# Softmax attention: VectorE adds the causal mask to the scores in PSUM, in place of mask matmuls

## The chip, the cores and the metric

One core of a Trainium2 chip runs the whole program. The metric is the device time of one execution in microseconds (us). The core's engines run side by side, each through its own queue in order, and meet at semaphores: TensorE (PE, with its weight loads as PEld), VectorE (DVE), ScalarE (ACT), GpSimd (POOL) and SyncE (SP), which issues the DMAs.

## The reference: what is computed

The program is a stack of six layers on x of shape (2, 1024, 128). The change touches the fifth, a causal softmax attention with 16 heads of 64 on the layer-normed x, whose result is added to x:

```python
scores = jnp.einsum('bhqd,bhkd->bhqk', Q, K)
causal = jnp.triu(jnp.ones((S, S), dtype=bool), k=1)
scores = jnp.where(causal, -jnp.inf, scores) / sqrt(DK)
attn = jax.nn.softmax(scores, axis=-1)
out = jnp.einsum('bhqk,bhkd->bhqd', attn, V)
out = out.transpose(0, 2, 1, 3).reshape(B, S, H * DK)
return jnp.einsum('bsh,dh->bsd', out, W_o)
```

Q and K carry a rotary embedding, and the kernel has put the factor 1/8 of the root into Q's rotary tables. The other layers are two ternary feed-forward layers, a decay attention and two expert layers; they are not changed.

## The kernel before, in words

The attention layer runs over 8 pairs of heads, and in each pair over 2 batches. I call one batch of one pair a **half**; there are 16. A half has 8 **steps**, numbered 0 to 7 here, one for each tile of 128 queries, in the order 7, 0, 6, 1, 5, 2, 4, 3 of `ORDER`: even steps are large (8, 7, 6, 5 key tiles), odd steps small (1, 2, 3, 4 key tiles). In a step both heads of the pair are handled together. Everything is written out by hand: each engine has its own loop over the steps, and within it a fixed order, so an instruction that waits holds up all that stands behind it on its engine.

What one step n does, engine by engine, with the lines of the profile:

- **PE**: the scores of both heads, q times k (line 1120), the two heads side by side on the upper and lower 64 rows of the array; then the mask matmuls (line 1125); then the product with V of step n-3 (line 1157) and the spreading of its inverse sums (line 1161); the transposes of the probabilities of step n-2, head 0 (line 1139); a **job** (a projection for the next half at lines 1098 or 1103, or the output mix of the last half at line 1170); and the transposes of step n-2, head 1.
- **DVE**: the row maxima of step n (line 1292, one for each head, in a large step; line 1297, both heads in one, in a small step); in small steps the work on the job of the step before (lines 1275 and 1276 for the rotary embedding, line 1266 for the mix); the inverse sums of step n-1; the odd transposed blocks of step n-2 copied from PSUM (line 1207); the scaling of a head's output (line 1306); in small steps at the end the work on this step's own job.
- **ACT**: the exponentials of step n (line 1230), which need the row maximum; the even transposed blocks copied from PSUM and the spread inverses (line 1212). In a large step the order is exponential of head 0, first even block, spread, exponential of head 1, second even block.

There are two PSUM buffers for transposed blocks, one filled for ACT, one for DVE. So the transposes of head 1 in a large step wait until ACT has copied the block of head 0, and ACT copies it only after the exponential of head 0 of the newer step. A projection's PSUM bank is handed on the same way: the next job waits on PE until DVE or ACT has emptied it (`projection_copied`).

The mask of -1e30 above the diagonal concerns only the last key tile of a step. Before the change it is accumulated by PE: 4 bf16 matmuls a step, two parts by two heads, each 64 rows deep, of 128 and of 64 columns, with `mask_l` (a half identity) and `mask_r` (half of the mask). The last of each head signals `score_done`.

Of the kernel before, what the change touches and what calls it, by code (L numbers as in the profile page):

```python
# [5 lines left out]
ALU = mybir.AluOpType  # L6
# [3 lines left out]
BF16 = mybir.dt.bfloat16  # L10
# [3 lines left out]
P = 128  # L14
# [76 lines left out]
def load_phase(nc, s, d):  # L91

    with ExitStack() as ctx:
        loaded = nc.alloc_semaphore(name="loaded")
        block = ctx.enter_context(nc.Block())

        @block.sync
        def _(sp):
            sp.dma_start(s.x[:, :, :], d["x"].rearrange("b (n p) c -> p (b n) c", p=P)).then_inc(loaded, 16)
            sp.dma_start(s.ident[:, :], d["eye"]).then_inc(loaded, 16)  # L100
            sp.dma_start(s.w_fc[:, :], d["w_fc"]).then_inc(loaded, 16)
            sp.dma_start(s.w_proj[:, :, :], d["w_proj"].rearrange("(n p) c -> p n c", p=P)).then_inc(loaded, 16)
            sp.dma_start(s.ffn_ln[:, :, :], d["ffn_ln"]).then_inc(loaded, 16)
            sp.dma_start(s.gate_w[:, :], d["gate_w"]).then_inc(s.other_loaded, 16)
            sp.dma_start(s.gate_b[:, :], d["gate_b"]).then_inc(s.other_loaded, 16)
            sp.dma_start(s.expert_b2[:, :], d["expert_b2"]).then_inc(s.other_loaded, 16)
            sp.dma_start(s.mask_f[:, :, :], d["causal"]).then_inc(s.other_loaded, 16)
            sp.dma_start(s.rope[:, :, :], d["rope"]).then_inc(s.tables_loaded, 16)
            for to, name in ((s.maa[:, :], "maa"), (s.maa_w1[:, :, :], "maa_w1"), (s.maa_w2[:, :, :], "maa_w2"),
                             (s.mix_w[:, :, :], "mix_w"), (s.decay_w2[:, :], "decay_w2"),  # L110
                             (s.decay_w_out[:, :], "decay_w_out"), (s.same_head[:, :], "same_head"), (s.head_mean[:, :], "head_mean"),
                             (s.head_of[:, :], "head_of"), (s.rest_holds_f[:, :], "rest_holds")):
                sp.dma_start(to, d[name]).then_inc(s.other_loaded, 16)
            for e in range(2):
                sp.dma_start(s.raw[:, e, :], d["experts"][e, :, :]).then_inc(s.raw_loaded[e], 16)
            sp.wait_ge(loaded, 16 * 5)

        @block.vector
        def _(dve):
            dve.memset(s.xT[:, :, :], 0.0)  # L120


def masks_phase(nc, s):

    with ExitStack() as ctx:
        block = ctx.enter_context(nc.Block())

        @block.vector
        def _(dve):
            dve.wait_ge(s.other_loaded, 16 * 14)  # L130
            dve.tensor_copy(s.mask_l[:, :, :], s.mask_f[:, 0:2, :])
            dve.tensor_copy(s.mask_r[:, :, :], s.mask_f[:, 2:4, :])
            dve.tensor_copy(s.rest_holds[:, :], s.rest_holds_f[:, :])


# [764 lines left out]
def softmax_attention_phase(nc, s, d, tag):  # L900

    PAIRS, DK = 8, 64
    TB = T // P
    ORDER = [7, 0, 6, 1, 5, 2, 4, 3]
    STEPS = [(b, i) for b in range(B) for i in ORDER]
    N = len(STEPS)
# [15 lines left out]
    with ExitStack() as ctx:  # L922
        def sem(name):
            return nc.alloc_semaphore(name=f"{tag}_{name}")
# [10 lines left out]
        q, k = sb("q", [P, B, T]), sb("k", [P, B, T])  # L935
# [7 lines left out]
        score = ps("score", [P, 4 * 512])  # L943
# [4 lines left out]
        x_rounded, x_split, w_rounded, w_split = sem("x_rounded"), sem("x_split"), sem("w_rounded"), sem("w_split")  # L948
        projection_copied, proj_done, v_done = sem("projection_copied"), sem("proj_done"), sem("v_done")
        rope_step, rope_done = sem("rope_step"), sem("rope_done")  # L950
        score_done, max_done, exp_done = sem("score_done"), sem("max_done"), sem("exp_done")
        inverse_done = sem("inverse_done")
        turned_done, copied, pv_done = sem("turned_done"), [sem("even_copied"), sem("odd_copied")], sem("pv_done")
        spread_copied, head_copied, mixed_done = sem("spread_copied"), sem("head_copied"), sem("mixed_done")
# [2 lines left out]
        OWN = (slice(0, DK), slice(DK, P))  # L957

        def large(n):
            return STEPS[n][1] >= 4  # L960

        def score_at(n, head):
            return head * (1024 if large(n) else 512)
# [121 lines left out]
        def _(pe):  # L1085
# [21 lines left out]
            def scores(p, n):  # L1107
                b, i = STEPS[n]
                if n % PHASE == 0:
                    pe.wait_ge(rope_done, p * (2 * NU) + (b * NU + NU))  # L1110
                if large(n):
                    pe.wait_ge(exp_done, p * (2 * N) + (2 * n + EXP0))
                else:
                    pe.wait_ge(exp_done, p * (2 * N) + (2 * n - 1 + EXP0))
                cols = P * (i + 1)
                for at in range(0, cols, 512):
                    upto = min(at + 512, cols)
                    for head in range(2):
                        base = score_at(n, head)
                        pe.matmul(score[:, base + at:base + upto], q[OWN[head], b, P * i:P * i + P], k[OWN[head], b, at:upto],  # L1120
                                  start=True, stop=(upto < cols), skip_group_check=True)
                for part in range(2):
                    for head in range(2):
                        lo = score_at(n, head) + P * i + DK * part
                        mm = pe.matmul(score[:, lo:lo + P - DK * part], s.mask_l[OWN[head], part, :],  # L1125
                                       s.mask_r[OWN[head], part, DK * part:P], start=False, stop=(part == 1),
                                       skip_group_check=True)
                        if part == 1:
                            mm.then_inc(score_done, 1)

            def turn(p, n, of_head):
# [129 lines left out]
        def _(dve):  # L1261
# [16 lines left out]
            def take_job(p, before, n):  # L1278
                if has_job(p, n):
# [3 lines left out]
                    elif kind == "mix":  # L1283
                        add_mixed(*mixes(p, before, n), number)

            def row_max(p, n, heads):
                cols = P * (STEPS[n][1] + 1)
                if len(heads) == 1:
                    head, = heads
                    at = score_at(n, head)  # L1290
                    dve.wait_ge(score_done, p * (2 * N) + (2 * n + head + 1))
                    dve.tensor_reduce(neg_max[:, n, head:head + 1], score[:, at:at + cols], AX_X, ALU.max, negate=True)\  # L1292
                       .then_inc(max_done, 1)
                else:
                    both = score[:, 0:1024].rearrange("p (h c) -> p h c", h=2)[:, :, 0:cols]
                    dve.wait_ge(score_done, p * (2 * N) + (2 * n + 2))
                    dve.tensor_reduce(neg_max[:, n, :], both, AX_X, ALU.max, negate=True).then_inc(max_done, 2)

            def invert(p, n):
# [20 lines left out]
            def steps(p, before):  # L1320
                for n in iterations(p):
                    turns, m_turn = lagging(p, before, n, TURN_LAG)
                    odds = [z for z in QUADS[m_turn] if z[0] % 2 == 1] if m_turn is not None else []
                    pair, m = lagging(p, before, n, PV_LAG)
                    done, last = lagging(p, before, n, 1)
                    if p is not None:
                        for heads in ((0,), (1,)) if large(n) else ((0, 1),):
                            row_max(p, n, heads)
                    if p is not None and not large(n):
                        take_job(p, before, n - 1)  # L1330
                    if last is not None:
                        invert(done, last)
                    copy_quad(dve, dve.tensor_copy, turns, m_turn, odds[:1])
                    if m is not None:
                        scale_head(pair, m)
                    copy_quad(dve, dve.tensor_copy, turns, m_turn, odds[1:])
                    if p is not None and not large(n):
                        take_job(p, before, n)
                if p is None:
                    for g in range(2):  # L1340
                        add_mixed(before, 1, g)

            pairs(dve, steps)


# [477 lines left out]
def layout_more(np, i):  # L1823
# [14 lines left out]
    c = np.concatenate([cos, cos, one] * 2)  # L1838
# [4 lines left out]
    for n, w in enumerate((wq, wk, wv)):  # L1843
        attn_in[:8, :, n] = w.reshape(8, 128, 128).transpose(0, 2, 1)
    attn_out = i["L1_attn_W_o"].reshape(128, 8, 128).transpose(1, 2, 0)
    halves = np.stack([np.eye(128, dtype=np.float32), np.triu(np.full((128, 128), -1e30, np.float32), 1)]).reshape(2, 2, 64, 128)
    causal = np.concatenate([halves.transpose(2, 0, 1, 3).reshape(64, 4, 128)] * 2)

    vec = lambda name: i["L0_attn_" + name].reshape(128)
    maa = np.stack([vec("time_maa_" + f) for f in "wkvrgx"] + [vec("time_decay"), vec("ln_w"), vec("ln_b")], axis=1)  # L1850
# [8 lines left out]
    head = np.arange(128) // 8  # L1859
# [26 lines left out]
def program(nc, d, out):  # L1886
    with ExitStack() as ctx:
        def sb(name, shape, dt=F32):
            return ctx.enter_context(nc.sbuf_tensor(name, shape, dt))

        s = Store()
# [5 lines left out]
        s.gate_b = sb("gate_b", [P, 15])  # L1897
        s.expert_b2 = sb("expert_b2", [P, D])
        s.rope = sb("rope", [P, 4, T])
        s.mask_f = sb("mask_f", [P, 4, P])  # L1900
        s.mask_l, s.mask_r = sb("mask_l", [P, 2, P], BF16), sb("mask_r", [P, 2, P], BF16)
        s.norm_semaphores = [ctx.enter_context(nc.semaphore(f"norm_{name}"))
                             for name in ("stats_step", "std_done", "normed_done", "turned_done")]
        s.raw = sb("raw", [P, 2, 2 + 512])
# [64 lines left out]
```

## Time and profile before

| what | value |
|---|---|
| median of 3 runs | 1456.59 us (1456.16 to 1461.1) |
| the profiled execution, its time | 1462.4 us |
| its span, from the first to the last instruction | 1460.4 us |
| mean granted TensorE clock | 0.945 of full speed |
| PE busy over the span | 1271.5 us (87%) |
| DVE, ACT, POOL busy | 1024.2 us (70%), 789.5 us (54%), 454.0 us (31%) |
| the attention layer's steps | from about 588 us to 1215 us of the span |
| mask matmuls (line 1125) | 512, median 216 ns in their records |

The profiled execution lies 5.8 us above the median of the runs, of which 2.0 us are the difference between its time and its span. The busy shares are means over six layers; for the change only the attention layer's own stretch counts. Records of matmuls overlap, so a PE that reads busy is not a PE at its peak.

### The profile page before, as it was taken

The numbers are of one execution on the slowest core, as the hardware profiler recorded it, in microseconds if no ns is written. First come the engines' busy times: TensorE is split into PE (matmuls) and PEld (weight loads), VectorE is DVE, ScalarE is ACT, GpSimd is POOL, SyncE is SP. The second block draws the span as 40 slices with busy tenths as digits, with TensorE's granted clock in tenths as the row PEclk, the third lists the DMA queues.
The fourth block names the chain that finished last, engine by engine and source line by source line (L and its number), as shares of the span: only waits on it lengthen the run. The fifth ranks groups of instructions, "written<-read, shape, count | busy, mean of one in ns | idle before, by whom it ended". The sixth has DMA issues, their size and how long they took to land. (4 is left out here: it accounts for less than half of the span.)

```text
span 1460.4 us, 29034 instructions
## 1 busy us (share of the span) xinstructions
PE 1271.5 (87%) x9600; PEld 940.4 (64%) x9600; DVE 1024.2 (70%) x2104; ACT 789.5 (54%) x1640; POOL 454.0 (31%) x465
## 2 busy tenths in 40 slices
PE   3776389787999995899999999999999986899998
PEld 2633346475777773566777777777777765677776
DVE  4745757567799996566666666666666655699997
ACT  2434235254777782455455555545554543777775
POOL 1224433143344432323222222223232201244441
PEclk9988669888999996899999999999999998999999
DMA  4000000000333320000000000000000000133332
GB/s 156 1 0 1 0 2 2 1 1 8 107 114 124 120 72 22 6 2 5 5 1 7 0 7 0 7 0 7 0 5 2 2 3 1 46 111 131 113 108 65
DMA packets 18489, 49.89 MB, mean 34 GB/s; under 512 B 2515, under 2 KB 9043, under 8 KB 14419
## 3 DMA queue, kind: packets, MB, share of 16 engines
q1 hardware_dynamic: 18420, 49.01, 10.0%
q8 instruction: 40, 0.66, 0.2%
q14 instruction: 29, 0.23, 0.1%
HBM read 47.67 MB, written 1.33 MB: 34 GB/s over the span
## 5 line engine op out<-in xcount | busy, mean ns | idle before, releaser
L1230 ACT ACTIVATE layer_prob<-layer_score,layer_neg_max 128x1024 f32<-128x1024 f32 (+7 forms) x256 | 189.3, 742 | 273.4 <-DVE layer_neg_max L1292 155.1
L1065 POOL TENSOR_TENSOR layer_by_sin<-layer_by_sin,rope 128x512 f32<-128x512 f32 x64 | 82.6, 1290 | 412.8 <-DVE layer_by_sin L1276 412.7
L1207 DVE COPY layer_probT<-layer_turned 128x384 f32<-128x384 f32 (+1 forms) x192 | 93.3, 486 | 156.1 <-PE layer_turned L1139 155.0
L1669 ACT ACTIVATE layer_h<-layer_up,raw 128x512 f32<-128x512 f32 x272 | 184.2, 681 | 29.6 <-PE layer_up L1555 18.7
L1139 PE MATMUL layer_turned<-ident,layer_prob 128*128 128x128 f32 x1152 | 177.4, 282 | 25.0 <-ACT layer_probT L1212 25.0
L1699 DVE TENSOR_TENSOR layer_gated<-layer_h,layer_gate 128x512 f32<-128x512 f32 x210 | 175.0, 844 | 14.9 <-DMA layer_gate<-layer_gate_rows 11.3
L1709 DVE TENSOR_TENSOR layer_h_lo<-layer_gated,layer_h_hi 128x512 fp32r<-128x512 f32 x210 | 170.8, 814 | 0.0
L1139 PEld LDWEIGHTS layer_turned<-ident,layer_prob 128*128 128x128 f32 x1152 | 126.0, 141 | 66.9 <-ACT layer_probT L1212 29.2
L1157 PE MATMUL layer_out<-layer_probT,layer_v 128*64 128x128 f32 x2304 | 155.1, 279 | 12.1 <-ACT layer_probT L1212 7.7
L1647 ACT ACTIVATE layer_h_hi<-layer_gated 128x512 fp32r<-128x512 f32 x210 | 131.9, 629 | 61.4 <-DVE layer_gated L1699 58.4
L1120 PE MATMUL layer_score<-layer_k,layer_q 64*128 64x512 f32 (+3 forms) x768 | 161.4, 525 | 2.2 <-ACT layer_prob L1230 2.2
L1292 DVE TENSOR_REDUCE layer_neg_max<-layer_score 128x1 f32<-128x1024 f32 (+3 forms) x128 | 124.6, 1015 | 30.2 <-PE layer_score L1125 30.2
L1157 PEld LDWEIGHTS layer_out<-layer_probT,layer_v 128*64 128x64 f32 x2304 | 124.6, 137 | 24.1 <-ACT layer_probT L1212 7.5
L1553 PE MATMUL layer_up<-layer_n_hi,layer_w_hi 128*128 128x512 f32 x272 | 121.6, 447 | 2.3 <-DVE layer_n_lo L1786 1.0
L1212 ACT ACTIVATE layer_probT<-layer_turned 128x512 f32<-128x512 f32 (+1 forms) x192 | 105.2, 548 | 8.9 <-PE layer_turned L1139 8.5
L1555 PE MATMUL layer_up<-layer_n_hi,layer_w_lo 128*128 128x512 f32 x272 | 107.8, 396 | 0.0
L1554 PE MATMUL layer_up<-layer_n_lo,layer_w_hi 128*128 128x512 f32 x272 | 107.7, 396 | 0.0
L1495 POOL TENSOR_TENSOR layer_w_hi<-raw,layer_zeros 128x256 fp32r<-128x256 f32 x68 | 68.9, 1013 | 124.0 <-DMA raw<-in_experts 124.0
L1120 PEld LDWEIGHTS layer_score<-layer_k,layer_q 64*128 64x128 f32 x768 | 64.5, 188 | 57.4 <-issue 55.0
L1576 PE MATMUL layer_acc<-layer_h_hi,layer_w_hi 128*128 128x512 f32 x238 | 97.3, 409 | 1.7 <-DVE layer_h_lo L1709 1.2
L1578 PE MATMUL layer_acc<-layer_h_hi,layer_w_lo 128*128 128x512 f32 x238 | 93.3, 392 | 0.0
L1577 PE MATMUL layer_acc<-layer_h_lo,layer_w_hi 128*128 128x512 f32 x238 | 93.3, 392 | 0.0
(241 smaller groups left out, 2410.2 us busy)
## 6 DMA issues: line engine op xcount, KB each, us to landing
layer_gate<-layer_gate_rows SPq DMA_DIRECT2D x30, 1024.0 KB, 4.7
raw<-in_experts SPq DMA_DIRECT2D x34, 257.0 KB, 2.7
rope<-in_rope SPq DMA_DIRECT2D x1, 2048.0 KB, 8.1
layer_w_in<-in_attn_in SPq DMA_DIRECT2D x8, 128.0 KB, 2.0
out<-x SPq DMA_DIRECT2D x1, 1024.0 KB, 5.1
layer_w_in<-in_attn_in SPq DMA_DIRECT2D x8, 64.0 KB, 1.8
layer_w_out<-in_attn_out SPq DMA_DIRECT2D x8, 64.0 KB, 1.8
maa_w<-in_maa_w SPq DMA_DIRECT2D x1, 320.0 KB, 7.9
```

The costliest lines, as they stand in the source:

```text
L1120: pe.matmul(score[:, base + at:base + upto], q[OWN[head], b, P * i:P * i + P], k[OWN[head], b, at:upto], start=True, stop=(upto < cols), s ...
L1139: mm = pe.transpose(turned[:, z % 2, P * (kb - lo):P * (kb - lo) + P], prob[:, n % NPROB, head, P * kb:P * kb + P], s.ident[:, :])
L1157: pe.matmul(out[OWN[head], 0, :], v[:, TB * b + kb, OWN[head]], probT[:, n % NTURNED, head, P * kb:P * kb + P], start=(kb == 0), stop=(kb ...
L1230: act.activation(prob[:, n % NPROB, head, 0:P * (i + 1)], score[:, at:at + P * (i + 1)], ACT.Exp, bias=neg_max[:, n, head:head + 1], accum ...
L1292: dve.tensor_reduce(neg_max[:, n, head:head + 1], score[:, at:at + cols], AX_X, ALU.max, negate=True)\
L1553: pe.matmul(slot, w_hi[:, parity, cols], n_hi[:, k, :], start=True, stop=False)
L1554: pe.matmul(slot, w_hi[:, parity, cols], n_lo[:, k, :], start=False, stop=False)
L1555: pe.matmul(slot, w_lo[:, parity, cols], n_hi[:, k, :], start=False, stop=True).then_inc(up_done, 1)
L1647: act.activation(h_hi[:, u, :], (h if shared(e) else gated)[:, u % RING, :], ACT.Copy).then_inc(hi_done, 1)
L1669: act.activation(h[:, u % RING, :], up[:, u % RING, :], ACT.Gelu, bias=raw[:, parity, u % 2:u % 2 + 1])\
L1699: dve.tensor_tensor(to, h[:, u % RING, :], gate[:, parity, 512 * (u // 2):512 * (u // 2) + 512], ALU.mult)\
L1709: dve.tensor_tensor(h_lo[:, u, :], (h if shared(e) else gated)[:, u % RING, :], h_hi[:, u, :].bitcast(F32), ALU.subtract).then_inc(lo_done, 1)
```

## The change

The mask matmuls go. Instead DVE adds the mask, now a 128x128 fp32 tile in SBUF, to the last key tile of both heads' scores, in PSUM and in place, with one instruction a step that waits for the scores of both heads. A new semaphore `masked` carries this to the row maxima, which wait for it. The bf16 copies of the mask, made once by DVE ahead of the second layer, go, and the load of the mask shrinks from four 128x128 tiles to one.

```diff
         def _(dve):
             dve.wait_ge(s.other_loaded, 16 * 14)
-            dve.tensor_copy(s.mask_l[:, :, :], s.mask_f[:, 0:2, :])
-            dve.tensor_copy(s.mask_r[:, :, :], s.mask_f[:, 2:4, :])
...
                     for head in range(2):
                         base = score_at(n, head)
-                        pe.matmul(score[:, base + at:base + upto], q[OWN[head], b, P * i:P * i + P], k[OWN[head], b, at:upto],
-                                  start=True, stop=(upto < cols), skip_group_check=True)
-                for part in range(2):
-                    for head in range(2):
-                        lo = score_at(n, head) + P * i + DK * part
-                        mm = pe.matmul(score[:, lo:lo + P - DK * part], s.mask_l[OWN[head], part, :],
-                                       s.mask_r[OWN[head], part, DK * part:P], start=False, stop=(part == 1),
-                                       skip_group_check=True)
-                        if part == 1:
+                        mm = pe.matmul(score[:, base + at:base + upto], q[OWN[head], b, P * i:P * i + P],
+                                       k[OWN[head], b, at:upto], start=True, stop=True)
+                        if upto == cols:
                             mm.then_inc(score_done, 1)
...
+            def mask_future(p, n):
+
+                apart, i = score_at(n, 1), STEPS[n][1]
+                last = score[:, 0:2 * apart].rearrange("p (h c) -> p h c", h=2)[:, :, P * i:P * i + P]
+                dve.wait_ge(score_done, p * (2 * N) + (2 * n + 2))
+                dve.tensor_tensor(last, last, s.mask[:, :].unsqueeze(1).to_broadcast([P, 2, P]), ALU.add).then_inc(masked, 1)
+
             def row_max(p, n, heads):
                 cols = P * (STEPS[n][1] + 1)
+                dve.wait_ge(masked, p * N + (n + 1))
                 if len(heads) == 1:
                     head, = heads
                     at = score_at(n, head)
-                    dve.wait_ge(score_done, p * (2 * N) + (2 * n + head + 1))
...
                     if p is not None:
+                        mask_future(p, n)
                         for heads in ((0,), (1,)) if large(n) else ((0, 1),):
                             row_max(p, n, heads)
```

How the instructions stand on the two engines concerned, from the last pair of heads. PE at the end of the scores of step 0 before (line 1120 scores, 1125 mask, 1157 product with V, 1161 inverses, 1139 transposes):

```order
L1120 MATMUL layer_score<-layer_k,layer_q 128x512 x4
L1125 MATMUL layer_score<-mask_r,mask_l 128x128 x2
L1125 MATMUL layer_score<-mask_r,mask_l 128x64 x2
L1157 MATMUL layer_out<-layer_probT,layer_v 64x128 x6
L1161 MATMUL layer_out<-ident,layer_inverse 64x128 x2
L1139 MATMUL layer_turned<-ident,layer_prob 128x128 x5
```

The same place in the changed kernel, whose lines are numbered a little lower:

```order
L1118 MATMUL layer_score<-layer_k,layer_q 128x512 x4
L1149 MATMUL layer_out<-layer_probT,layer_v 64x128 x6
L1153 MATMUL layer_out<-ident,layer_inverse 64x128 x2
L1131 MATMUL layer_turned<-ident,layer_prob 128x128 x5
L1096 MATMUL layer_projected<-layer_x_hi,layer_w_hi 128x512
```

The product with V now stands right behind the scores. DVE from the end of step 1 into step 2 before (copy of a transposed block, scaling, the two rotary instructions of step 1's job, then the row maxima of step 2):

```order
L1207 COPY layer_probT<-layer_turned 128x512
L1306 TENSOR_TENSOR layer_headT<-layer_out,layer_spread 128x128
L1275 TENSOR_TENSOR layer_by_cos<-layer_projected,rope 128x512
L1276 STREAM_SHUFFLE layer_by_sin<-layer_projected 128x512
L1292 TENSOR_REDUCE layer_neg_max<-layer_score 128x1 x2
L1301 RECIPROCAL layer_inverse<-layer_total 128x2
```

And in the changed kernel:

```order
L1199 COPY layer_probT<-layer_turned 128x512
L1304 TENSOR_TENSOR layer_headT<-layer_out,layer_spread 128x128
L1267 TENSOR_TENSOR layer_by_cos<-layer_projected,rope 128x512
L1268 STREAM_SHUFFLE layer_by_sin<-layer_projected 128x512
L1283 TENSOR_TENSOR layer_score<-layer_score,mask 128x2x128
L1291 TENSOR_REDUCE layer_neg_max<-layer_score 128x1 x2
L1299 RECIPROCAL layer_inverse<-layer_total 128x2
```

The mask stands between the rotary work and the maxima. DVE in step 3 before, where the rotary work on step 2's job stands behind the maximum:

```order
L1207 COPY layer_probT<-layer_turned 128x512
L1297 TENSOR_REDUCE layer_neg_max<-layer_score 128x2
L1275 TENSOR_TENSOR layer_by_cos<-layer_projected,rope 128x512
L1276 STREAM_SHUFFLE layer_by_sin<-layer_projected 128x512
L1301 RECIPROCAL layer_inverse<-layer_total 128x2
```

And in the changed kernel:

```order
L1199 COPY layer_probT<-layer_turned 128x512
L1283 TENSOR_TENSOR layer_score<-layer_score,mask 128x2x128
L1295 TENSOR_REDUCE layer_neg_max<-layer_score 128x2
L1267 TENSOR_TENSOR layer_by_cos<-layer_projected,rope 128x512
L1268 STREAM_SHUFFLE layer_by_sin<-layer_projected 128x512
L1299 RECIPROCAL layer_inverse<-layer_total 128x2
```

Here the rotary work moves behind the mask too.

## Rows read from the trace of the kernel before

**Rows 1.** Stretch, its length, busy us of PE, PEld, DVE, ACT, POOL; granted clock, DMA

```profile
830.00:910.00 80.00, 75.52 (x758) 56.94 (x758) 51.11 (x111) 42.17 (x111) 21.84 (x18) 1.00 0.01 3
```

**Rows 2.** Waits, 590 to 1225 us: us in total, times, longest

```profile
PE layer_turned L1139 <- ACT layer_probT L1212: 25.0, 49, 1.4
```

**Rows 3.** Timeline of step 0 into step 1: start, length, engine, [idle before]

```profile
825.97 0.25 PE L1125 MATMUL layer_score<-mask_r,mask_l 64*128 64x128 bf16 x4
826.15 0.88 PE L1157 MATMUL layer_out<-layer_probT,layer_v 128*64 128x128 f32 x12
826.25 2.36 DVE L1292 TENSOR_REDUCE layer_neg_max<-layer_score 128x1 f32<-128x1024 f32 x2 [0.56 <-PE layer_score L1125]
...
828.81 0.59 ACT L1212 ACTIVATE layer_probT<-layer_turned 128x512 f32<-128x512 f32 x1
...
829.45 0.76 PE L1139 MATMUL layer_turned<-ident,layer_prob 128*128 128x128 f32 x5 [0.81 <-ACT layer_probT L1212]
...
831.20 0.66 PE L1157 MATMUL layer_out<-layer_probT,layer_v 128*64 128x128 f32 x8 [0.48 <-ACT layer_probT L1212]
```

**Rows 4.** Timeline from the end of step 1 through step 2

```profile
834.57 0.69 DVE L1207 COPY layer_probT<-layer_turned 128x512 f32<-128x512 f32 x1 [2.00 <-PE layer_turned L1139]
...
835.98 0.73 DVE L1276 STREAM_SHUFFLE layer_by_sin<-layer_projected 128x512 f32<-128x512 f32 x1
...
836.61 2.07 DVE L1292 TENSOR_REDUCE layer_neg_max<-layer_score 128x1 f32<-128x896 f32 x2
...
839.44 0.44 PE L1139 MATMUL layer_turned<-ident,layer_prob 128*128 128x128 f32 x2 [0.24 <-ACT layer_probT L1212]
```

**Rows 5.** Timeline of step 3

```profile
841.00 0.25 PE L1125 MATMUL layer_score<-mask_r,mask_l 64*128 64x128 bf16 x4
...
841.38 0.69 DVE L1297 TENSOR_REDUCE layer_neg_max<-layer_score 128x2 f32<-128x512 f32 x1
...
842.60 0.73 DVE L1276 STREAM_SHUFFLE layer_by_sin<-layer_projected 128x512 f32<-128x512 f32 x1
...
843.52 0.25 PEld L1098 LDWEIGHTS layer_projected<-layer_x_hi,layer_w_hi 128*128 128x128 f32 x1
```

**Rows 6.** Timeline of step 4

```profile
849.01 0.55 PE L1139 MATMUL layer_turned<-ident,layer_prob 128*128 128x128 f32 x3 [0.37 <-ACT layer_probT L1212]
```

**Rows 7.** Timeline of step 6

```profile
855.70 1.56 DVE L1292 TENSOR_REDUCE layer_neg_max<-layer_score 128x1 f32<-128x640 f32 x2 [0.65 <-PE layer_score L1125]
...
857.42 0.59 ACT L1212 ACTIVATE layer_probT<-layer_turned 128x512 f32<-128x512 f32 x1
...
858.07 0.87 PE L1139 MATMUL layer_turned<-ident,layer_prob 128*128 128x128 f32 x6
```

**Rows 8.** Timeline of step 7

```profile
860.22 1.23 DVE L1297 TENSOR_REDUCE layer_neg_max<-layer_score 128x2 f32<-128x1024 f32 x1 [0.82 <-PE layer_score L1125]
...
861.36 0.68 DVE L1266 TENSOR_TENSOR x<-layer_projected,x 128x512 f32<-128x512 f32 x1
...
862.09 1.16 PE L1170 MATMUL layer_projected<-layer_w_out,layer_headT 128*128 128x128 f32 x8
```

**Rows 9.** DVE groups by shape, 587 to 1225 us: busy us, mean ns

```profile
L1275 DVE TENSOR_TENSOR layer_by_cos<-layer_projected,rope 128x512 f32<-128x512 f32 x60 | 40.8, 680 | 1.7 <-PE layer_projected L1098 1.7
L1306 DVE TENSOR_TENSOR layer_headT<-layer_out,layer_spread 128x128 f32<-128x128 f32 x127 | 36.3, 286 | 25.8 <-ACT layer_spread L1212 25.8
```

**Rows 10.** Timeline of DVE in the first expert layer, each waiting for the other

```profile
354.98 0.41 DVE L1790 TENSOR_TENSOR layer_score<-layer_acc,gate_b 128x240 f32<-128x240 f32 x1 [2.46 <-PE layer_acc L1536]
355.42 0.40 DVE L1793 TENSOR_REDUCE layer_top<-layer_score 128x16 f32<-128x240 f32 x1
```

**Rows 11.** Last half: timeline at step 0's end, busy times (as Rows 1) of step 1

```profile
1182.82 0.74 PE L1139 MATMUL layer_turned<-ident,layer_prob 128*128 128x128 f32 x5 [1.41 <-ACT layer_probT L1212]
...
1183.50:1188.60 5.10, 4.64 (x41) 4.02 (x40) 0.79 (x3) 2.34 (x9) 0.00 (x0) 0.67 0.01 2
```

**Rows 12.** Timeline ahead of the second layer

```profile
64.96 0.29 DVE L131 CAST mask_l<-mask_f 128x256 bf16<-128x256 f32 x1 [0.32 <-PEq L218]
```

More of the change, by code:

```diff
@@ L106, in _ @@
             sp.dma_start(s.expert_b2[:, :], d["expert_b2"]).then_inc(s.other_loaded, 16)
-            sp.dma_start(s.mask_f[:, :, :], d["causal"]).then_inc(s.other_loaded, 16)
+            sp.dma_start(s.mask[:, :], d["causal"]).then_inc(s.other_loaded, 16)
             sp.dma_start(s.rope[:, :, :], d["rope"]).then_inc(s.tables_loaded, 16)
@@ L950, in softmax_attention_phase @@
         rope_step, rope_done = sem("rope_step"), sem("rope_done")
-        score_done, max_done, exp_done = sem("score_done"), sem("max_done"), sem("exp_done")
+        score_done, masked, max_done, exp_done = sem("score_done"), sem("masked"), sem("max_done"), sem("exp_done")
         inverse_done = sem("inverse_done")
@@ L1295, in row_max @@
                     both = score[:, 0:1024].rearrange("p (h c) -> p h c", h=2)[:, :, 0:cols]
-                    dve.wait_ge(score_done, p * (2 * N) + (2 * n + 2))
                     dve.tensor_reduce(neg_max[:, n, :], both, AX_X, ALU.max, negate=True).then_inc(max_done, 2)
@@ L1845, in layout_more @@
     attn_out = i["L1_attn_W_o"].reshape(128, 8, 128).transpose(1, 2, 0)
-    halves = np.stack([np.eye(128, dtype=np.float32), np.triu(np.full((128, 128), -1e30, np.float32), 1)]).reshape(2, 2, 64, 128)
-    causal = np.concatenate([halves.transpose(2, 0, 1, 3).reshape(64, 4, 128)] * 2)
+    causal = np.triu(np.full((128, 128), -1e30, np.float32), 1)
     vec = lambda name: i["L0_attn_" + name].reshape(128)
@@ L1899, in program @@
         s.rope = sb("rope", [P, 4, T])
-        s.mask_f = sb("mask_f", [P, 4, P])
-        s.mask_l, s.mask_r = sb("mask_l", [P, 2, P], BF16), sb("mask_r", [P, 2, P], BF16)
+        s.mask = sb("mask", [P, P])
         s.norm_semaphores = [ctx.enter_context(nc.semaphore(f"norm_{name}"))
```

## The prediction

> **What bounds the kernel now.** I first read the busy times of the attention layer alone, since the other five layers don't change. Over 80 us in its middle TensorE is busy for 75.52 us, VectorE for 51.11, ScalarE for 42.17, at the full granted clock, 1.00 [rows 1]. So PE looks like the bound, and work taken from it like time gained. The list of waits says what the missing 4.5 us are: PE's transposes wait 25.0 us in all, 49 times, for a copy by ScalarE [rows 2]: three times in each of the 16 halves, and once more. I then walked through one half step by step in the timeline, asking at each step what PE waits for last.
>
> In step 0 the mask matmuls begin at 825.97, the first row maximum at 826.25, ScalarE's copy at 828.81 (behind the exponential of head 0, which needs that maximum), and it ends at 829.40; the transposes of head 1 start at 829.45 after 0.81 us of idle PE [rows 3]. So the even step is set by a chain: scores, maximum, exponential, copy, transposes. Steps 2 and 4 end the same way, with 0.24 and 0.37 us of idle [rows 4, 6]. In step 6 the copy ends at 858.01 and the transposes start at 858.07, so the chain just touches there [rows 7]. Before the maximum there are two cases: in steps 0 and 6 DVE itself waits for the scores [rows 3, 7]; in steps 2 and 4 it comes late from the job's rotary work, in step 2 with a shuffle from 835.98 to 836.71, and the maximum starts at 836.61 [rows 4].
>
> Odd steps: in step 1 PE waits 0.48 us for ScalarE's second copy of step 0 [rows 3]. In step 7 the job's matmuls wait for DVE's addition, which ends at 862.04 while they start at 862.09; it stands behind the maximum, and that waits for the scores [rows 8]. In step 3 the shuffle behind the maximum ends at 843.33, and PE takes up the projection's weights at 843.52 [rows 5]: DVE isn't last, with a little to spare. Step 5 alone shows no wait of PE behind its scores.
>
> **The change part by part.**
>
> *Four mask matmuls a step go.* From their start to the product with V it is 0.18 us, 825.97 to 826.15 [rows 3]. They stream 128 and 64 columns with the heads side by side, 192 columns, 0.08 us at 2.4 GHz. The other 0.10 us I take for the changeover to weights that fill the array, which is needed behind the scores as well. So the gain is between 0.08 and 0.18 us a step, and I take 0.08. PE profits only where it isn't waiting for a copy: in step 5, 0.08. In step 1 it would arrive earlier at a wait whose end doesn't move by that: 0.
>
> *The mask on DVE.* No row shows an instruction of this shape with PSUM as its output. With a PSUM input and 128 columns it takes 286 ns, with 512 columns 680 ns [rows 9]; the line between gives 0.42 us for 256. The maximum behind it waits for its semaphore: of two DVE instructions that depend on each other, the second starts 0.44 us after the first, which is 0.41 long [rows 10], so the wait adds 0.03, and the maximum comes 0.45 us later. Independent instructions overlap: the maximum of step 2 starts 0.10 before the shuffle's end [rows 4]. The bounds are 0.19 (the 128-column row with that overlap) and 0.71 (the 512-column row with the wait); I take 0.45, as the width lies between the rows. The Trainium skill (VectorE: DVE Perf Modes, The DRAIN you can't avoid) says that a semaphore between chained VectorE instructions costs nothing extra. By that rule the term would be 0.32 and the sum below smaller by 0.13 in six steps of 16 halves, 12 us; the two rows don't agree with it, and I go by them.
>
> *Both heads at once.* The mask waits for both heads' scores. Where DVE waits for one head, the maximum starts 0.28 us after the mask matmuls' start (step 0); where it waits for two, 0.38 us (step 3) [rows 3, 5]. So large steps in which DVE waits for the scores lose another 0.10.
>
> *Step by step*, relative to the step before:
> - steps 0 and 6 (bound by the scores): -0.08 + 0.10 + 0.45 = +0.47 each;
> - steps 2 and 4 (bound by DVE's own work, which PE's earlier scores don't help): +0.45 each;
> - step 1: 0; step 5: -0.08;
> - step 7: -0.08 + 0.45 = +0.37, whole, as the job already waits;
> - step 3: the shuffle moves by 0.37. DVE's signal reaches PE 0.05 us after an instruction's end (862.04 to 862.09 in [rows 8]), so of the 0.19 us between 843.33 and 843.52 [rows 5] 0.14 is slack, and 0.23 is lost.
>
> The sum is 2.36 us a half, 37.8 for 16. The first half has no mix to add in step 7 and the last no rotary work in step 3: -0.6. In steps 1 and 5 the mask itself costs nothing, as DVE later in the step waits for transposes, 2.00 us in step 1 [rows 4], which hides it; without that cover it would be 0.37 each. The two casts ahead of the second layer, 0.29 us each [rows 12], go: at most -0.6. That makes +37. The smaller load of the mask I cost at nothing: it stands among loads that run while the first layers compute.
>
> *The clock.* PE will idle longer. In the last half it already does, since there is no projection to fill the gap: 1.41 us ahead of step 0's transposes, and in the step behind it the granted clock fell to the lower of its two levels, 1.2 GHz, for a part: mean 0.67 over 5.10 us [rows 11], a third of 5.10 or 1.7 us lost. With 0.81 us of idle it stayed up [rows 1, 3]. After the change step 0 idles for 0.81 + 0.47 + 0.08 = 1.36 us, close to the 1.41. I can't tell from two cases how often it will fall; I take 4 of 16 halves, 7 us, between 0 and 16 halves, 27 us.
>
> **The sum.** 37 + 7 = +44. Against the profiled execution that is 1462.4 + 44 = 1506 us (a span of 1504). That execution lies 5.8 us above the median of 1456.6, so I forecast **1500 us**.
>
> **Rivals.**
> - *The clock holds*: the stalls alone, 1456.6 + 37 = 1494 us. For it: at 0.81 us it never fell. Against: the last half.
> - *The clock falls in nearly every half*: 37 + 27, 1521 us.
> - *The mask is cheap*: at the lower bound of 0.19 the sum is smaller by 0.26 x 96 = 25, so +12, 1469 us. For it only that one narrow row.
> - *TensorE is the bound* (the other side): then each step gains up to 0.18, 128 steps 23 us, 1434 us, and with 0.08 only 10, 1446 us. For it: 75.52 of 80 us busy [rows 1]. Its place is the transposes of head 1 in even steps: it decides if these have more than 0.47 us to spare behind ScalarE's copy. Against it: they wait for that copy already [rows 2, 3, 4, 6]. The Trainium skill (Perfetto Trace Analysis, Identifying the Most-Contended Engine) would have this engine relieved first, and speaks for this rival; the trace agrees that it is the busiest, but not that it is the one waited for.
> - *It cancels*: within 0.5% of before. This would need the mask to add under 0.14 us in the six steps, less than any row.
>
> **How the numbers follow.** Stalls with some falls of the clock 0.55 (1494 to 1514), the clock holds 0.24, it falls nearly always 0.06, a cheap mask 0.05, it cancels 0.04, TensorE is the bound 0.06. The forecast is the first. The range is 1482 to 1520: down to a mask of 0.33 us with the clock up (-12 on 1494), up to a mask of 0.55 (+10) with the clock falling in about ten halves; it leaves out the last three cases and half of the one with the clock always falling, 0.18. A measurement of this kernel tells about 0.5%, 7 us, from no change. Faster by more: 0.06; within: 0.04; slower: 0.90.
>
> **What would show it.** DVE has 128 new instructions of about 0.42 us, some 54 us more busy time, and the maximum follows each by 0.45 us from start to start. PE's wait of the transposes for ScalarE's copy grows from 25.0 us in 49 to some 55 to 60 us in 64 waits. Step 7's job and step 3's projection wait for DVE. From the scores to the product with V behind them, 0.08 us less. The granted clock falls in some of steps 1. I would be wrong if the row maxima of even steps start less than 0.4 us later against their scores than before, if DVE's instruction into PSUM takes another time than 0.42 us, or if step 0 shows the same idle PE as before.

## The result, and the profile after

The changed kernel takes 1501.64 us (median of 4 runs, 1500.38 to 1503.06) against 1456.38 us for the kernel before (4 runs, 1456.1 to 1461.1): a ratio of 1.0298 with a 95% interval of 1.0273 to 1.0323. It is slower by 45 us; 1500 were forecast. The two profiled executions, 1503.06 and 1462.4 us, lie only 40.7 us apart, since the runs of the kernel before lie near 1456 and near 1462 us and its profiled one is of the upper group.

The time went where the steps are. From the first scores to the last the attention layer takes 663.9 us instead of 623.0, 40.9 us more, so the whole difference lies there. The table gives the length of a step from its first scores to those of the next, as worked out from both traces, and the sum of its growth over the 16 halves (15 for step 7):

| step | before, us | after, us | growth, us | forecast | sum over the halves | of it at the low clock |
|---|---|---|---|---|---|---|
| 0 | 5.88 / 5.99 | 6.30 / 6.41 | +0.42 | +0.47 | +7.2 | |
| 1 | 4.24 | 4.23 | 0.00 | 0 | +5.1 | +6.4, -1.6 |
| 2 | 6.08 | 6.47 / 6.56 | +0.39 / +0.48 | +0.45 | +6.9 | |
| 3 | 4.14 | 4.31 | +0.18 | +0.23 | +2.9 | |
| 4 | 5.33 | 5.73 | +0.40 | +0.45 | +6.7 | |
| 5 | 4.31 | 4.22 | -0.09 | -0.08 | -0.9 | |
| 6 | 4.63 | 5.06 | +0.42 | +0.47 | +6.8 | |
| 7 | 4.64 | 5.03 | +0.39 | +0.37 | +6.2 | |

(Two values are those of the two batches; the lengths and the growth are those of the halves in the middle, while the sums take in the first and the last.) The timeline of step 0 after, in a half whose scores begin at 757.51 (start, length, engine, idle before it):

```profile
757.51 1.99 PE L1118 MATMUL layer_score<-layer_k,layer_q 64*128 64x512 f32 x8
...
759.42 0.88 PE L1149 MATMUL layer_out<-layer_probT,layer_v 128*64 128x128 f32 x12
759.57 0.43 DVE L1283 TENSOR_TENSOR layer_score<-layer_score,mask 128x256 f32<-128x256 f32 x1 [0.60 <-PE layer_score L1118]
...
760.03 2.35 DVE L1291 TENSOR_REDUCE layer_neg_max<-layer_score 128x1 f32<-128x1024 f32 x2
...
762.58 0.59 ACT L1204 ACTIVATE layer_probT<-layer_turned 128x512 f32<-128x512 f32 x1
...
763.22 0.76 PE L1131 MATMUL layer_turned<-ident,layer_prob 128*128 128x128 f32 x5 [1.31 <-ACT layer_probT L1204]
...
764.97 1.31 PE L1149 MATMUL layer_out<-layer_probT,layer_v 128*64 128x128 f32 x20 [0.56 <-ACT layer_probT L1204]
```

Against [rows 3] the chain is the same, only longer: the mask starts where the maximum stood, the maximum 0.46 us behind it, ScalarE's copy and the transposes as much later, and TensorE idles for 1.31 instead of 0.81 us. Steps 2 and 4 show it too, where VectorE comes from its rotary work (line 1268); these rows answer to [rows 4, 6]:

```profile
769.75 0.73 DVE L1268 STREAM_SHUFFLE layer_by_sin<-layer_projected 128x512 f32<-128x512 f32 x1
...
770.38 0.43 DVE L1283 TENSOR_TENSOR layer_score<-layer_score,mask 128x256 f32<-128x256 f32 x1
...
770.84 2.09 DVE L1291 TENSOR_REDUCE layer_neg_max<-layer_score 128x1 f32<-128x896 f32 x2
...
773.68 1.09 PE L1131 MATMUL layer_turned<-ident,layer_prob 128*128 128x128 f32 x8 [0.80 <-ACT layer_probT L1204]
...
783.84 0.98 PE L1131 MATMUL layer_turned<-ident,layer_prob 128*128 128x128 f32 x7 [0.85 <-ACT layer_probT L1204]
```

Idle TensorE there was 0.24 and 0.37 us, and is 0.80 and 0.85. The small steps 3 and 7 after, which answer to [rows 5, 8]:

```profile
775.48 0.43 DVE L1283 TENSOR_TENSOR layer_score<-layer_score,mask 128x256 f32<-128x256 f32 x1
...
776.01 0.69 DVE L1295 TENSOR_REDUCE layer_neg_max<-layer_score 128x2 f32<-128x512 f32 x1
...
777.23 0.73 DVE L1268 STREAM_SHUFFLE layer_by_sin<-layer_projected 128x512 f32<-128x512 f32 x1
...
778.01 0.19 PEld L1096 LDWEIGHTS layer_projected<-layer_x_hi,layer_w_hi 128*128 128x128 f32 x1
...
796.92 0.68 DVE L1258 TENSOR_TENSOR x<-layer_projected,x 128x512 f32<-128x512 f32 x1
...
797.65 1.16 PE L1162 MATMUL layer_projected<-layer_w_out,layer_headT 128*128 128x128 f32 x8 [0.33 <-DVE x L1258]
```

In step 3 the weights of the projection now start 0.05 us behind the shuffle's end (777.96), so the slack of [rows 5] is used up, and in step 7 the job waits 0.33 us for the addition of the mix. The waits of TensorE and of the mask over the attention layer (us in total, times, longest), which answer to [rows 2]:

```profile
PE layer_turned L1131 <- ACT layer_probT L1204: 55.5, 64, 1.9
DVE layer_score L1283 <- PE layer_score L1118: 50.8, 83, 6.5
PE layer_out L1149 <- ACT layer_probT L1204: 9.0, 16, 0.6
PE layer_projected L1162 <- DVE x L1258: 6.1, 16, 0.9
```

The transposes wait 64 times, 55.5 us in all, where it was 49 times and 25.0: in the middle halves it is now in steps 0, 2, 4 and 6, and was in steps 0, 2 and 4. The new instructions as one group (busy us, mean ns):

```profile
L1283 DVE TENSOR_TENSOR layer_score<-layer_score,mask 128x256 f32<-128x256 f32 x128 | 55.2, 431 | 50.8 <-PE layer_score L1118 50.8
```

Last, the clock. In four halves after the first, in which it is low for a part in both kernels, the granted clock fell during step 1; one of these steps (805.37 to 811.20) is 5.83 us long instead of 4.23. The busy times of a stretch that begins in it (columns as in [rows 1]):

```profile
807.00:812.20 5.20, 5.20 (x35) 3.97 (x33) 2.08 (x7) 1.68 (x6) 2.55 (x2) 0.67 0.00 0
```

TensorE is busy all the time there, at a mean clock of 0.67. Step 1 of the last half had that mean clock in the kernel before [rows 11]; after the change it kept the full clock and takes 3.52 us instead of 5.12, which gives 1.6 us back.

### The profile page after: what moved, and what is told of

Its sections match the earlier page's. It is cut to its first block and busy times, and to the rows that moved or that the text cites. A ratio compares the mean times of both kernels' runs of the same rounds, so it can differ in the third digit from the quotient of the medians.

```text
span 1501.3 us, 28226 instructions
## 1 busy us (share of the span) xinstructions
PE 1271.2 (85%) x9088; PEld 922.0 (61%) x9088; DVE 1077.8 (72%) x2230; ACT 787.6 (52%) x1640; POOL 452.1 (30%) x465
## 5 line engine op out<-in xcount | busy, mean ns | idle before, releaser
L1131 PE MATMUL layer_turned<-ident,layer_prob 128*128 128x128 f32 x1152 | 179.0, 284 | 55.5 <-ACT layer_probT L1204 55.5
```

The source lines that it names most:

```text
L1131: mm = pe.transpose(turned[:, z % 2, P * (kb - lo):P * (kb - lo) + P], prob[:, n % NPROB, head, P * kb:P * kb + P], s.ident[:, :])
```

## The experiments

My theory: in the large steps the addition sits inside the chain from the scores to ScalarE's copy, on which TensorE's transposes wait; in steps 3 and 7 it delays a job; elsewhere it is hidden. The first rival: TensorE is the bound, and the addition hides a gain. The second: an addition on VectorE has a price wherever it stands. Nine runs follow; each was measured beside runs of the kernel before, whose medians were 1457.3 to 1457.5 us.

**1. No mask at all.** This leaves the causal mask out of the computation.

```diff
-                dve.wait_ge(masked, p * N + (n + 1))
...
+                    dve.wait_ge(score_done, p * (2 * N) + (2 * n + head + 1))
...
-                        mask_future(p, n)
```

> The changed kernel without the mask addition on VectorE: nobody adds the causal mask, so this part of the computation is left out. The maximum waits for the scores again, head by head in large steps. Theory (the even steps are set by the chain scores, maximum, exponential, copy, transposes, and the whole loss is the addition inside that chain): against the kernel before it only saves the mask matmuls, which buys 0.145 us in the score-bound steps 0 and 6 and 0.09 in step 5, some 8 us in 16 halves: 1447 to 1450 us, and the granted clock falls in none or one of the steps 1. Rival (TensorE is the bound, the addition only hides it): each of the 128 steps gains 0.08 to 0.18 us, 1434 to 1446 us. Second rival (the loss is not in the addition but in the order of TensorE's instructions without the mask matmuls): it stays above 1480 us.

Measured: 1454.49 us, ratio 0.9969 (0.9953 to 0.9986). The timeline of step 0, in a half whose scores begin at 745.36:

```profile
747.38 2.35 DVE L1291 TENSOR_REDUCE layer_neg_max<-layer_score 128x1 f32<-128x1024 f32 x2 [0.47 <-PE layer_score L1118]
...
749.93 0.59 ACT L1204 ACTIVATE layer_probT<-layer_turned 128x512 f32<-128x512 f32 x1
...
750.57 0.77 PE L1131 MATMUL layer_turned<-ident,layer_prob 128*128 128x128 f32 x5 [0.80 <-ACT layer_probT L1204]
```

TensorE idles for 0.80 us again, as with mask matmuls. So their removal is worth 3.0 us by the medians (1457.51 to 1454.49) and 4.5 by the ratio, and the addition on VectorE costs 47 (1501.6 to 1454.5). Both rivals named there fall: 1434 to 1446 and over 1480 were not seen. My own size was too large: steps 0, 5, 6 and 7 are shorter by 0.08 to 0.09 us each (5.88 to 5.80, 4.31 to 4.22, 4.63 to 4.55, 4.64 to 4.56) and the others not at all; I had expected 0.145 in steps 0 and 6, which came from comparing the start of a maximum with that of an addition. Here a maximum stands against a maximum, and the value of the prediction, 0.08, holds.

**2. The addition in the large steps only**, mask matmuls in the odd ones. Here `on_dve(n)` asks whether a step's number in its half, 0 to 7, stands in the list. Experiments 3, 8 and 9 are this edit with another list, 8 and 9 with the order of experiment 6 as well.

```diff
+        ON_DVE = (0, 2, 4, 6)
...
+                for part in range(0 if on_dve(n) else 2):
...
+                        if on_dve(n):
+                            mask_future(p, n)
```

> The addition on VectorE in the large steps 0, 2, 4 and 6 only; the mask matmuls as before in the odd steps. Theory: the four large steps lose +0.42, +0.39, +0.40 and +0.42 us as in the changed kernel, 1.63 us a half and 26 us in 16, and the odd steps nothing; the clock may still fall in some steps 1, which is 0 to 6.4 us: 1482 to 1489 us. Rival (each addition costs the same wherever it stands): 64 of the 128 additions, half of 45, 1479 us, and step 1, 3, 5 and 7 would be as long as in the changed kernel only if they had the addition, which here gives nothing to tell; the step lengths decide: by the theory step 7 is at 4.64 and step 3 at 4.14 us again.

Measured: 1489.49 us, ratio 1.0216 (1.0184 to 1.0248). Steps 0 and 6 take 6.31 and 5.06 us, as in the changed kernel, and steps 3 and 7 are back at 4.13 and 4.64. Half of the additions thus cost 32 us of the 45, and the 1479 us of an equal price for each is refuted. The time lies 0.5 us above what I expected, as steps 2 and 4 lose 0.48 us here (6.57 and 5.81) and not 0.39 and 0.40.

**3. The addition in steps 1 and 5 only.**

```diff
+        ON_DVE = (1, 5)
```

> The addition on VectorE in steps 1 and 5 only, where VectorE waits for transposes later in the step; the mask matmuls as before in the other six. Theory: step 1 unchanged at 4.23 us, step 5 shorter by 0.09 us, so -1.4 us in 16 halves: 1455 us, no change that the measurement tells from nothing. Rival (each addition costs the same wherever it stands): 32 of 128 additions, a quarter of 45, +11: 1467 us.

Measured: 1459.66 us, ratio 1.0005 (0.9987 to 1.0023). Step 1 takes 4.23 us and step 5 takes 4.22 instead of 4.31. 32 additions of 0.43 us, 14 us of work on VectorE, cost nothing where VectorE waits for transposes later in the step. A price at every place, 1467 us, is refuted.

**4. Head by head.** In large steps each head's mask is an instruction of 128 columns ahead of that head's maximum.

```diff
+                    mask_head(p, n, head)
+                    dve.wait_ge(masked, masks_to(p, n, head))
                     dve.tensor_reduce(neg_max[:, n, head:head + 1], score[:, at:at + cols], AX_X, ALU.max, negate=True)\
...
```

> The changed kernel, but in the large steps each head's mask is added by an instruction of its own (128 columns) just ahead of that head's maximum, and waits for that head's scores alone. Theory: head 0's maximum comes later than before by the smaller instruction only, about 0.29 + 0.03 us instead of 0.42, and without the wait for the second head: 0.1 to 0.2 us less in each large step, 6 to 13 us in 16 halves, and the clock falls in fewer steps 1 (0 to 6.4 us back): 1484 to 1496 us. Rival (the chain's second half counts, from head 1's maximum to head 1's exponential, and two instructions cost VectorE more than one): no gain or a loss, 1502 to 1510 us.

Measured: 1491.39 us, ratio 1.0222 (1.0191 to 1.0252), 10 us less than the changed kernel. The timeline of VectorE and TensorE in step 0, scores from 751.08:

```profile
753.09 0.30 DVE L1281 TENSOR_TENSOR layer_score<-layer_score,mask 128x128 f32<-128x128 f32 x1 [0.47 <-PE layer_score L1118]
753.43 1.22 DVE L1300 TENSOR_REDUCE layer_neg_max<-layer_score 128x1 f32<-128x1024 f32 x1
...
754.57 0.29 DVE L1281 TENSOR_TENSOR layer_score<-layer_score,mask 128x128 f32<-128x128 f32 x1
...
754.89 1.23 DVE L1300 TENSOR_REDUCE layer_neg_max<-layer_score 128x1 f32<-128x1024 f32 x1
...
756.62 0.77 PE L1131 MATMUL layer_turned<-ident,layer_prob 128*128 128x128 f32 x5 [1.13 <-ACT layer_probT L1204]
```

Head 0's maximum starts 0.34 us behind its mask instead of 0.46, and the step takes 6.13 us instead of 6.30; step 6 gains as much (5.06 to 4.88). Two instructions cost VectorE more than one, and still these steps are shorter: what stands ahead of head 0's maximum counts. Steps 2 and 4 gained only 0.01 to 0.05 us (step 4 from 5.73 to 5.68), less than the 0.1 to 0.2 that I had expected: VectorE's copy ahead of the rotary work starts 0.09 to 0.12 us later there than in the changed kernel (in step 4 0.195 us behind the scores' start instead of 0.108, as in experiment 2). After the first half no step 1 fell to the low clock, in a profiled run (1486.56 us) that is the fastest of the four; so a part of the 10 us can be the clock.

**5. Step 0's idle time filled.** TensorE computes step 0's projection twice.

```diff
+                    for again in range(2 if number == 0 else 1):
+                        for part, (w, x) in enumerate(((w_hi, x_hi), (w_hi, x_lo), (w_lo, x_hi))):
```

> The changed kernel, with the projection of step 0 computed twice by TensorE (the second result, the same as the first, is the one used). It fills 0.64 us of the 1.2 to 1.3 us for which TensorE waits ahead of step 0's last transposes. Theory (the falls of the granted clock in steps 1 come from this idle stretch; they cost 4 x 1.6 us in the changed kernel's profile): no fall is left, or one, step lengths unchanged, 1495 to 1498 us. Rival 1 (the falls have nothing to do with this stretch): 1501 to 1503 us, with two to four falls in the profile. Rival 2 (TensorE has no such time to spare): +0.64 us a half, 1512 us.

Measured: 1498.4 us (1494.9 to 1504.07), ratio 1.0274 (1.0248 to 1.03). The transposes of step 0:

```profile
759.48 0.76 PE L1132 MATMUL layer_turned<-ident,layer_prob 128*128 128x128 f32 x5 [0.64 <-ACT layer_probT L1205]
```

The step still takes 6.31 us, so 0.64 us more work for TensorE in it is free, where the second rival had 0.64 us a half, 1512 us. After the first half no step 1 fell, but for the last half, which has no projection to double. The time alone doesn't tell it from the changed kernel, as the intervals overlap. What the profiles say of the clock together: of the 14 halves from the second to the last but one, none fell with 0.5 to 1.0 us of idle TensorE ahead of step 0's last transposes in the kernel before and in experiments 3 and 5, none with 1.0 to 1.3 in experiment 4 and none in experiments 6 to 9, where these transposes don't wait, but one in experiment 1 with 1.0; with 1.2 to 1.5 four fell in the changed kernel and one in experiment 2. So falls go with longer idle stretches, but the same stretch is seen with and without one. What decides a single half stays open.

**6. The copies taken out of the chain, with mask matmuls.** In large steps head 0's transposes come ahead of the product with V, ScalarE's two copies each ahead of the exponential that it stood behind, and VectorE's first copy between the two maxima.

```diff
+                    if m_turn is not None and large(n):
+                        turn(turns, m_turn, 0)
                     if m is not None:
                         times_v(pair, m)
...
+                    if large(n):
+                        copy_quad(act, copy, turns, m_turn, evens[:1])
                     if p is not None:
                         exp(p, n, 0)
...
+                    copy_quad(act, copy, turns, m_turn, evens[1:] if large(n) else evens)
                     if p is not None and large(n):
                         exp(p, n, 1)
...
+                        row_max(p, n, (0,) if large(n) else (0, 1))
+                    if large(n):
+                        copy_quad(dve, dve.tensor_copy, turns, m_turn, odds[:1])
+                    if p is not None and large(n):
+                        row_max(p, n, (1,))
```

> The kernel before (mask matmuls) with another order in the large steps: TensorE transposes head 0 of the step before ahead of the product with V, ScalarE copies the first even block ahead of its exponential of head 0 and the second ahead of that of head 1, VectorE copies its first block between the two maxima. So the copies for which TensorE waits no longer stand behind scores, maximum and exponential. Theory (that chain sets the even steps): TensorE's idle 0.81, 0.24 and 0.37 us in steps 0, 2, 4 and the 0.48 us of step 1 go in part, 1.2 to 2.4 us a half: 1418 to 1438 us. Rival (TensorE is the bound and the waits only move): 1450 to 1460 us. Second rival (the exponential of head 0, now behind a copy, is late for the next scores and transposes): over 1465 us.

**7. The same order, with the addition on VectorE in all steps.**

> The changed kernel (mask added by VectorE in all steps) with the same other order as the kernel beside it. Theory (the addition costs because it stands inside the chain to ScalarE's copy): with that chain cut, the addition costs only in the odd steps 3 and 7, where a job waits for VectorE, some 0.4 us a half, and its gain of 0.085 us of TensorE time shows in the others: 4 to 15 us above the kernel beside it, 1425 to 1450 us. Rival (VectorE itself is what the steps wait for once it has 54 us more work): the difference between the two stays at 40 us or more.

Measured: 1427.56 us, ratio 0.978 (0.9755 to 0.9805), and 1439.68 us, ratio 0.9871 (0.9848 to 0.9894), both as expected and far from their rivals. Step 0 with mask matmuls in this order (scores from 739.23):

```profile
741.24 0.77 PE L1139 MATMUL layer_turned<-ident,layer_prob 128*128 128x128 f32 x5
...
742.12 0.60 ACT L1214 ACTIVATE layer_probT<-layer_turned 128x512 f32<-128x512 f32 x1 [2.85 <-PE layer_turned L1139]
...
742.68 1.12 ACT L1232 ACTIVATE layer_prob<-layer_score,layer_neg_max 128x1024 f32<-128x1024 f32 x1
...
743.76 0.71 PE L1139 MATMUL layer_turned<-ident,layer_prob 128*128 128x128 f32 x5
```

The copy stands ahead of the exponential, and the transposes of head 1 wait for nobody. Over 520 us in the middle of the layer (columns as in [rows 1]), the kernel before, the changed kernel, and experiments 6 and 7:

```profile
660.00:1180.00 520.00, 494.03 (x4924) 372.81 (x4923) 332.07 (x714) 271.24 (x715) 141.31 (x116) 1.00 0.01 4
```

```profile
660.00:1180.00 520.00, 466.23 (x4227) 337.82 (x4222) 351.17 (x764) 251.40 (x668) 130.84 (x108) 0.99 0.01 3
```

```profile
660.00:1180.00 520.00, 516.47 (x5175) 392.21 (x5172) 344.43 (x743) 292.07 (x753) 141.20 (x116) 1.00 0.01 4
```

```profile
660.00:1180.00 520.00, 507.04 (x4638) 367.52 (x4634) 383.75 (x843) 287.48 (x740) 141.18 (x116) 1.00 0.01 4
```

TensorE is busy 95% before, 90% after the change, and 99% with the copies out of the chain: now it is the bound. There the addition costs 12 us by the medians (9 by the steps of the two profiles) and not 45, with the same 128 instructions on VectorE. The waits that it leaves in experiment 7, over the same stretch:

```profile
PE layer_out L1149 <- DVE layer_probT L1201: 7.5, 28, 0.3
PE layer_projected L1162 <- DVE x L1260: 4.8, 14, 0.4
```

By steps, against experiment 6: step 0 -0.04, step 1 +0.34, step 3 +0.19, step 7 +0.39; steps 2, 4, 5 and 6 are 0.085 to 0.09 shorter each. Step 1 I had not named: its product with V waits for a copy that VectorE makes late, as the addition of step 0 pushed it back.

**8 and 9. The addition only where it gains, and only where it costs**, in the order of experiment 6.

```diff
+        ON_DVE = (2, 4, 5, 6)
```

> The early transposes and copies, with the mask added by VectorE in steps 2, 4, 5 and 6 only and by mask matmuls in the other four. Theory (where TensorE waits for nobody in a step, the addition is hidden and the 0.085 us of mask matmuls is a gain): these four steps become 0.086 us shorter each than with mask matmuls throughout, 5.5 us in 16 halves, and the other four stay: 1422 us, against 1427.6 with mask matmuls throughout. Rival (each addition costs the same wherever it stands, and the 12 us between the two kernels with early transposes are its price): half of 12, 1434 us.

```diff
+        ON_DVE = (0, 1, 3, 7)
```

> The complement: the early transposes and copies, with the mask added by VectorE in steps 0, 1, 3 and 7 and by mask matmuls in steps 2, 4, 5 and 6. Theory (in these four steps somebody waits for VectorE): steps 0 and 1 together +0.30 us, step 3 +0.19, step 7 +0.39, 0.88 us a half or 14 us in 16 halves: 1442 us. Rival (each addition costs the same wherever it stands): half of 12, 1434 us, the same as the kernel beside it.

Measured: 1421.84 us, ratio 0.9764 (0.9737 to 0.979), and 1442.7 us, ratio 0.99 (0.9879 to 0.992). The same number of additions, 21 us apart, where an equal price for each would give 1434 us twice: the place decides. The busy times of experiment 8:

```profile
660.00:1180.00 520.00, 515.38 (x4996) 385.34 (x4994) 368.99 (x804) 294.87 (x757) 141.33 (x116) 1.00 0.01 4
```

Its steps 2, 4, 5 and 6 take 5.73, 4.84, 4.22 and 4.63 us where experiment 6 has 5.82, 4.93, 4.31 and 4.72. So it is the fastest version by its steps, 2.4% under the kernel before; its ratio and that of experiment 6 overlap, so that the last 5 us between them rest on the steps, not on the times.

## Why the prediction was right, and which of its terms were off

- **The bound.** That TensorE reads busiest and yet isn't what the large steps wait for was the reading on which the sign hung. Experiment 5 shows it for step 0 by free work on TensorE, experiment 1 by the 3.0 to 4.5 us that the removed matmuls were worth, and experiment 6 by the 30 us that TensorE's waits were worth. The Trainium skill (Perfetto Trace Analysis, Identifying the Most-Contended Engine) says to optimize the most-contended engine first, and that for TensorE matmul busy time is not a good measure of how close it is to its limit. The traces agree as far as TensorE's waits go, worth 30 us at 95% busy. Work taken from TensorE, as the rival had it, pays in full only in the order of experiment 6, where TensorE is busy 99%: there each step in which nobody waits for VectorE gains 0.085 us.
- **The mask on VectorE**, forecast 0.42 us long and 0.45 to the maximum: it measured 0.43, and 0.465 to the maximum of one head, 0.535 to that of both. The difference is the maximum's: where both wait for the same scores, an addition starts 0.07 us ahead of the two-head maximum (0.776 us behind the start of step 3's scores in the changed kernel, 0.844 in experiment 1).
- **Both heads at once**, forecast +0.10, was the term most off. Head 0's maximum starts 2.018 us behind the start of step 0's scores in experiment 1, the addition that waits for both heads 2.062 in the changed kernel: +0.044. Most of the 0.10 was that later start of the two-head maximum in step 3, which I had taken for a wait.
- **The mask matmuls**, forecast 0.08: in step 0 the product with V starts 1.918 us behind the scores' start instead of 2.003, so they took 0.085, the lower of the two bounds.
- **Steps 0 and 6** follow from these: -0.085 + 0.044 + 0.465 = +0.424, measured +0.42, forecast +0.47.
- **Steps 2 and 4**, forecast +0.45: +0.48 in experiment 2 and in one batch's steps 2 of the changed kernel, but +0.39 in the other batch's and +0.40 in steps 4. There VectorE's copy ahead of its rotary work starts 0.09 us sooner behind the transposes (0.11 instead of 0.20 us after the scores' start), and the maximum comes only 0.37 to 0.39 us later against the scores, under the 0.4 that the prediction had named as a sign of being wrong (0.425 in steps 0 and 6). Why the copy starts sooner wasn't tried.
- **Steps 3, 5 and 7** came as worked out, within 0.05 us, in the middle halves. In step 5 of the last half, which has no projection, the cover that the prediction named is gone, and it costs 0.39 us there; the sum had left that out. In step 7 of the first half, which has no mix, the sum had put the loss at nothing, but the next scores wait for the exponential there (TensorE idles for 1.34 us ahead of them instead of 0.50), and the step grew by 0.76 us.
- **The clock**: four falls were taken and four seen, 1.6 us each. But experiment 2, with the same idle stretch, shows one in those halves; the number is chance in part. The return of 1.6 us in the last half wasn't foreseen.
- **The sum**: the terms were forecast as +37 and +7. By steps the trace has 36.1 without the clock (40.9 less 6.4, plus 1.6) and 4.8 for it. The two casts, forecast at up to -0.6, gave nothing that shows: the first scores start at 588.4 us instead of 588.0. That the medians lie 45 us apart and not 41 is scatter, mostly of the kernel before, so the agreement of 1500 with 1501.64 us is in part chance.

## What to carry to other kernels

Work moved from the busiest engine costs or gains by the place where it lands: find, step by step, which wait ends last, and put it where the receiving engine waits later in the same step. A chain through three engines that share one buffer can leave the busiest engine idle; taking the hand-over out of the chain (here a copy ahead of the exponential) gained more, 30 us, than either way to add the mask. Then cheap work on the side engine gains what it takes from the bound, but only in the steps where nobody waits for it.

## What the hardware showed that I had not expected

- Of two dependent instructions on VectorE the second starts 0.03 to 0.04 us behind the first one's end (753.09 + 0.30 to 753.43 in experiment 4), of two independent ones 0.08 before it (753.43 + 1.22 to 754.57). So an addition and a maximum that waits for its semaphore are about 0.11 us further apart than two that don't wait for each other. The Trainium skill (VectorE: DVE Perf Modes, The DRAIN you can't avoid) found that a semaphore after each of eight copies cost nothing extra. These rows differ from that for a pair that waits, and the 0.32 us that the prediction gave by that rule was not seen, but 0.465; whether the semaphore or the dependence makes the difference isn't told apart here, as no dependent pair went without one.
- With PSUM as its input and output an addition took 0.30 us for 128 columns and 0.43 us for 256; a straight line through the two gives 0.13 us for 128 columns and 0.17 us that don't depend on them.
- A reduction over both heads, with two outputs, started 0.07 us later behind the same scores than an addition that waited for the same event (0.844 and 0.776 us, above); whether the outputs make the difference wasn't tried.
